# Loading the input in pairs of chunks in an attention kernel that TensorE bounds

**Profile.** How to read it: one execution, slowest core, us unless ns; L and a number is a source line. 1 busy time by engine, 2 the same in 40 slices (tenths; PEclk the granted TensorE clock), 3 DMA queues, 4 the chain that set the end, 5 groups by cost and what they waited for, 6 DMA issues and landing times.

```text
span 1422.1 us, 29272 instructions
## 1 busy us (share of the span) xinstructions
PE 1377.9 (97%) x10964; PEld 1071.7 (75%) x10964; DVE 992.0 (70%) x2242; ACT 885.9 (62%) x2278; POOL 473.3 (33%) x391
## 2 busy tenths in 40 slices
PE   3889999999999999999999999999999999999998
PEld 2778777777777777777777777777777777777764
DVE  5557867677686776867677686776867677675476
ACT  2456666656666666666656666666666656666664
POOL 2553333324333333333324333333333324333100
PEclk9999999999999999999999999999999999999999
DMA  6788998989999898998989888998998989876678
GB/s 207 148 175 182 208 204 198 211 199 204 205 200 214 192 222 194 207 209 195 213 199 212 202 195 213 185 228 195 208 211 193 213 195 218 197 161 146 139 169 202
DMA packets 637181, 279.80 MB, mean 197 GB/s; under 512 B 570992, under 2 KB 571248, under 8 KB 637040
## 3 DMA queue, kind: packets, MB, share of 16 engines
q1 hardware_dynamic: 635680, 277.66, 87.8%
q10 hardware_dynamic: 1360, 0.27, 0.1%
HBM read 68.16 MB, written 67.11 MB: 95 GB/s over the span
## 4 chain that ended last, share of the span: by engine, by line
PE 86%; ACT 1%; DVE 1%; issue 0%; ACTq 0%; DVEq 0%
PE ps L700 7%; PE ps L702 7%; PE ps L701 7%; PE ps L717 7%; PE ps L719 7%; PE ps L718 7%; PE ps L682 7%; PE ps L683 7%; PE ps L684 7%; PE ps L663 7%; PE ps L665 7%; PE ps L664 7%; PE ps L732 0%; PE ps L733 0%; PE ps L734 0%; ACT ps L349 0%
## 5 line engine op out<-in xcount | busy, mean ns | idle before, releaser
L305 POOL TENSOR_TENSOR xsp<-xn,xsp 128x1024 f16<-128x1024 f32 x128 | 272.1, 2126 | 719.2 <-ACT xsp L333 719.2
L358 ACT ACTIVATE late<-ps,rden 128x256 f16<-128x256 f32 x512 | 214.5, 470 | 258.1 <-DVE rden L547 258.1
L539 DVE SCALAR_TENSOR_TENSOR klo<-ps,khi 128x512 f16<-128x512 f32 x256 | 177.0, 691 | 245.7 <-ACT khi L339 245.3
L663 PE MATMUL ps<-wkh,xsp 128*128 128x256 f16 x1024 | 280.5, 274 | 12.1 <-POOL xsp L305 12.1
L682 PE MATMUL ps<-xt,khi 128*128 128x258 f16 x1024 | 280.8, 274 | 8.0 <-DVE klo L539 5.7
L684 PE MATMUL ps<-xt,klo 128*128 128x258 f16 x1024 | 281.8, 275 | 0.0
L700 PE MATMUL ps<-by,xsp 128*128 128x256 f16 x1024 | 278.8, 272 | 2.7 <-DVE late L553 2.7
L664 PE MATMUL ps<-wkl,xsp 128*128 128x256 f16 x1024 | 280.5, 274 | 0.0
L665 PE MATMUL ps<-wkh,xsp 128*128 128x256 f16 x1024 | 280.4, 274 | 0.0
L683 PE MATMUL ps<-xt,khi 128*128 128x256 f16 x1024 | 279.7, 273 | 0.0
L702 PE MATMUL ps<-by,xsp 128*128 128x256 f16 x1024 | 279.1, 273 | 0.0
(11 more groups left out here) (101 smaller groups left out, 1808.9 us busy)
## 6 DMA issues: line engine op xcount, KB each, us to landing
xs<-in_x SPq DMA_DIRECT2D x128, 512.0 KB, 4.5
out<-xs SPq DMA_DIRECT2D x127, 512.0 KB, 3.2
xt<-xsp SPq DMA_TRANSPOSE x128, 4.9
late<-late SPq DMA_TRANSPOSE x120, 4.6
late<-in_L_conv_w_qkv SPq DMA_DIRECT2D x1, 768.0 KB, 5.3
out<-xs SPq DMA_DIRECT2D x2, 256.0 KB, 3.0
late<-in_L_conv_w_proj ACTq DMA_DIRECT2D x1, 256.0 KB, 5.5
by<-bx SPq DMA_TRANSPOSE x16, 4.9
```

The lines of the kernel that those rows point to most:

```text
L663: T.matmul(k_out, x_hi[:, h, at], wkh[:, h, :], start=(h == 0), stop=False)
```

**Starting point.**

| what | value |
|---|---|
| median of 3 runs | 1424.74 us (1422.83 to 1425.78) |
| the profiled execution | 1423.89 us, span 1422.1 us |
| busy TensorE, VectorE, ScalarE, GpSimd | 1377.9, 992.0, 885.9, 473.3 us |
| TensorE busy in 0 to 60 us | 32.02 us |
| TensorE busy in 60 to 200 us | 133.64 us |
| TensorE busy in 400 to 1000 us | 600.00 us |
| DMA share in 400 to 1000 us | 0.92 |
| granted TensorE clock, mean | 0.997 of full speed |

**Reference program.**

```python
def ref(x, w_qkv, w_proj, bn_gamma, bn_beta, bn_mean, bn_var):
    xf = x.reshape(B, C, N)                      # x here: _gn(x), N = 4096
    qkv = jnp.einsum('oc,bcn->bon', w_qkv, xf)
    qkv = qkv.reshape(B, C, 3, N).transpose(0, 3, 1, 2)
    q = jax.nn.relu(qkv[..., 0])
    k = jax.nn.relu(qkv[..., 1])
    v = qkv[..., 2]                              # and a column of ones
    kv = jnp.einsum('bnc,bnv->bcv', k, v)
    out = jnp.einsum('bnc,bcv->bnv', q, kv)
    out = out[..., :-1] / (out[..., -1:] + EPS)
    y = jnp.einsum('oc,bcn->bon', w_proj, out.transpose(0, 2, 1))
    scale = bn_gamma / jnp.sqrt(bn_var + BN_EPS)
    y = (y - bn_mean[:, None]) * scale[:, None] + bn_beta[:, None]
    return y.reshape(B, C, H, W)
x = x + ref(_gn(x), ...)
```

**Patch.** From chunk 12 on, two neighbouring chunks are loaded by one transfer of 1 MB, issued in every second (even) slot. Chunks 0 to 11 are loaded singly, all ahead of the first slot (before, 11 of them were). The buffer keeps the rows of a pair side by side, so that a channel's 1024 pixels are contiguous in SBUF. The statistics of a pair are taken in the two halves of the odd slot behind the load; in slot 0 those of chunks 8 and 10 stand in the first half, and those of 9 and 11 in the second.

```diff
+    PAIRS = 4
+    SINGLE = LEAD + 1
-        xs = sb("xs", [P, XR, H, CH])
+        xs = sb("xs", [P, XR // 2, H, 2 * CH])
+        def xs_of(g):
+            return xs[:, g // 2 % (XR // 2), :, g % 2 * CH:(g % 2 + 1) * CH]
...
             def load(g):
                 b, j = divmod(g, NCH)
-                if g >= XR:
-                    sp.wait_ge(s_store, 16 * (g - XR + 1))
                 if g >= LOADS:
                     sp.wait_ge(s_load[g % LOADS], 16 * (g // LOADS))
-                sp.dma_start(xs[:, g % XR], xd[b, :, :, bass.ds(j * CH, CH)]).then_inc(s_load[g % LOADS], 16)
+                sp.dma_start(xs_of(g), xd[b, :, :, bass.ds(j * CH, CH)]).then_inc(s_load[g % LOADS], 16)
+
+            def load_pair(g):
+                b, j = divmod(g, NCH)
+                n = (g - SINGLE) // 2
+                if g >= XR:
+                    sp.wait_ge(s_store, 16 * (g - XR + 2))
+                if n >= PAIRS:
+                    sp.wait_ge(s_pair[n % PAIRS], 16 * (n // PAIRS))
+                sp.dma_start(xs[:, g // 2 % (XR // 2)], xd[b, :, :, bass.ds(j * CH, 2 * CH)]
+                             ).then_inc(s_pair[n % PAIRS], 16)
...
-            for g in range(LEAD):
+            for g in range(SINGLE):
                 load(g)
...
-                if i == 0 and s + LEAD < NC:
-                    load(s + LEAD)
+                if i == 0 and s % 2 == 0 and SINGLE <= s + LEAD - 1 < NC:
+                    load_pair(s + LEAD - 1)
...
             def channel_stats(g):
-                dve.wait_ge(s_load[g % LOADS], 16 * (g // LOADS + 1))
-                for h in range(H):
-                    V.bn_stats(bst[:, h, g % NCH, :], xs[:, g % XR, h, :]).then_inc(s_bst, 1)
+                if g < SINGLE:
+                    dve.wait_ge(s_load[g % LOADS], 16 * (g // LOADS + 1))
+                else:
+                    n = (g - SINGLE) // 2
+                    dve.wait_ge(s_pair[n % PAIRS], 16 * (n // PAIRS + 1))
+                for h in range(H):
+                    V.bn_stats(bst[:, h, g % NCH, :], xs_of(g)[:, h, :]).then_inc(s_bst, 1)
...
                     if s == 0 and i == 0:
                         vectors()
                         channel_stats(NCH)
+                        channel_stats(NCH + 2)
                         projection_lo()
                     if s == 0 and i == 1:
                         channel_stats(NCH + 1)
+                        channel_stats(NCH + 3)
...
-                    if i == 1 and s + LEAD - 1 < NC:
-                        channel_stats(s + LEAD - 1)
+                    if s % 2 == 1 and SINGLE <= s + LEAD - 2 + i < NC:
+                        channel_stats(s + LEAD - 2 + i)
```

More of the change, by code:

```diff
@@ L168, in attention_program @@
         s_set = sem("s_set")
+        s_pair = [sem(f"s_pair{k}") for k in range(PAIRS)]
         s_load = [sem(f"s_load{k}") for k in range(LOADS)]
@@ L225, in store @@
                         sp.wait_ge(s_out, H * g + h + 1)
-                        sp.dma_start(od[b, :, h, bass.ds(j * CH, CH)], xs[:, g % XR, h]).then_inc(s_last, 16)
+                        sp.dma_start(od[b, :, h, bass.ds(j * CH, CH)], xs_of(g)[:, h]).then_inc(s_last, 16)
                     return
@@ L230, in store @@
                     sp.wait_ge(s_store, 16 * g)
-                sp.dma_start(od[b, :, :, bass.ds(j * CH, CH)], xs[:, g % XR]).then_inc(s_store, 16)
+                sp.dma_start(od[b, :, :, bass.ds(j * CH, CH)], xs_of(g)).then_inc(s_store, 16)
             def turn_x(g):
@@ L299, in normalise @@
                 for h in range(H):
-                    nc.gpsimd.tensor_scalar(xn[:, h, :], xs[:, g % XR, h, :], gneg[:, b % 2, h:h + 1],
+                    nc.gpsimd.tensor_scalar(xn[:, h, :], xs_of(g)[:, h, :], gneg[:, b % 2, h:h + 1],
                                             grstd[:, b % 2, h:h + 1], ALU.add, ALU.mult).then_inc(s_xn, 1)
@@ L342, in add_bias @@
                 for h in range(H):
-                    A.activation(xs[:, g % XR, h, :], xs[:, g % XR, h, :], ACT.Identity,
+                    A.activation(xs_of(g)[:, h, :], xs_of(g)[:, h, :], ACT.Identity,
                                  bias=obias[:, h:h + 1], scale=1.0).then_inc(s_xb, 1)
@@ L562, in finish @@
                 dve.wait_ge(s_xb, u + 1)
-                V.scalar_tensor_tensor(xs[:, g % XR, h, :], ps[:, 6 + h, :], oscale[:, h:h + 1],
-                                       xs[:, g % XR, h, :], ALU.mult, ALU.add).then_inc(s_out, 1)
+                V.scalar_tensor_tensor(xs_of(g)[:, h, :], ps[:, 6 + h, :], oscale[:, h:h + 1],
+                                       xs_of(g)[:, h, :], ALU.mult, ALU.add).then_inc(s_out, 1)
             def sums_out(b):
```

**After the run.** Change in run time: +2.3%.

The changed kernel takes 1457.38 us (median of 4 runs, 1455.7 to 1458.84), the kernel before beside it 1423.9 us. The ratio is 1.0233, 95% interval 1.0214 to 1.0252: about 33 us slower. The profiled executions span 1454.2 us against 1422.1 us, 32.1 us more.

What follows compares the result with a forecast made beforehand. The prediction took TensorE to bound the kernel where the change acts. Its sum was 1424.7 us before, plus 1.4 at the start and 0.5 for VectorE's waits, about 1426.5 us, with a range of 1421.5 to 1438.

Steps and rivals of the forecast that it cites:

- TensorE bounds the kernel, and the change can only make it wait: Whole kernel, TensorE busy for all of 400 to 1000 us: moved transfers or vector work cannot make it faster.
- A pair lands in 6 to 7 us in a gap of 4 to 5: Odd slots: a pair lands later than VectorE wants its first chunk, so VectorE stands 1 to 3 us every second slot.
- It catches up within the pair: VectorE's idle 1.4 us per half and PSUM double buffers absorb its waits, leaving 0 to 2 us on the path.
- At the start, one chunk's statistics move up: Start: one chunk's statistics come half a slot earlier, ahead of the second low half of the keys; plus 1.4 us.
- The strongest way to a slower time: Pairs land later, behind two transposes; TensorE loses 0.3 us in each of 58: about 1444 us; slower by over 0.2%: 0.32.

**Why the prediction was wrong.**

The change made the kernel 33 us slower (1457.38 against 1423.9 us). The main cause: VectorE wants a pair one slot after its issue, and a 1 MB pair, all of which must land before either chunk may be used, then often isn't there; TensorE has to wait for what VectorE does behind it. With the statistics asked for half a slot later and everything else left as changed, the kernel took 1425.34 us.

The prediction was 1426.5 us, at most 1438, with most of the chance on no difference.

- *TensorE bounds the kernel, and the change can only make it wait.* Right. The span grew by 32.1 us, and TensorE's busy sum only from 1377.9 to 1383.8 us, so that 26.2 us of it are waiting.
- *A pair lands in 6 to 7 us in a gap of 4 to 5, so VectorE stands 1 to 3 us in every second slot.* Right in mechanism and in the mean: landing took 6.1 us, and from 200 to 1250 us there were 40 waits that sum to 65.7 us, 1.6 us each. The gap is no constant: in the kernel before, the next slot's first transpose left 3.8 us behind the load of 604.98 us, and 4.8 to 6.0 us behind the next three loads.
- *It catches up within the pair, so almost all of it is off the path: 0 to 2 us (0.5 in the sum).* This step failed: the steady part cost about 16.4 us (measured by beginning with pairs only at chunk 24: 1440.43 against 1424.06 us). The slack was read as an average over 75 halves, and waits of at most 1.4 us are indeed free: with the pair issued earlier at each image boundary, 28 of them were left from 200 to 1250 us, and TensorE was busy throughout. But they are not alike. In the first slot of each image SyncE issues one more transpose ahead of the pair, which so leaves about 3 us later; the 12 waits behind it between 200 and 1250 us were 2.8 to 4.7 us long, the 28 others there at most 1.7. And right behind that stands a place where TensorE has no second buffer: the product writes the PSUM bank of the latest output, and waits for VectorE to finish that output, which stands behind both statistics. TensorE waited there 16.9 us in 13 places, against once, for 1.6 us, in the kernel before. With the pair issued ahead of that transpose, and nothing else altered, it waited there once again, for 1.6 us.
- *At the start, one chunk's statistics move up: plus 1.4 us.* The term is about right, for TensorE's first wait for the low half of the keys grew from 3.6 to 5.1 us; and the kernel that asks later and keeps this move is 1.3 us slower than the one before, which agrees, though that remainder was not tried alone. What failed is that it was taken for the whole of the start, whose loss was 17.0 us (1457.38 less 1440.43). The slot of 10.5 us and its gap were read in the middle of the run. In the start a slot is about 5.3 us, so a pair, with a median of 6.1 us, can't land in one: VectorE waited 6.36 us for the first pair and 6.63 us for one at the first image boundary, with the keys that TensorE wanted behind it. Asking half a slot later brought nearly all of that back too.
- *The strongest way to a slower time: VectorE's delay goes through to TensorE by 0.3 us in each of 58 pairs, about 1444 us.* The direction was right, and so was its reason, that the pair leaves behind transposes; the distribution was wrong: nothing at most pairs, 0.6 to 1.6 us at nearly every image boundary, and several us in the first slots. Spread evenly it looked unlikely; the places where it could not be absorbed were not looked for.

Bunching the bytes was not the cause. Two loads of 512 KB in the place of each pair, in the same slots and with the same statistics, took 1427.25 us. The transfers did gain by size (one pair in 6.1 us, two singles of 4.5 us each before), and the packets fell from 637181 to 621404, but no transfer set the pace, and so nothing came of it.

The Trainium skill, DMA: Bandwidth & Descriptors, Rules for kernel authors, asks for transfers of at least 1 MiB for the most bandwidth, and also says: "Issue the DMA early, do compute, wait on its semaphore late". The runs here agree with the second: with each 1 MB transfer in its slot, moving the wait half a slot later took 32 us off. The first agrees with the times to landing, 6.1 us for 1 MB against 4.5 us for half as much, but the kernel's time did not gain by it.

**What to carry to other kernels.**

Joining two loads delays the first half to the landing of both; before doing so, compare the time from issue to landing with the time from issue to the first wait, at the shortest slot (the start) and in the slot where most stands ahead in the queue, not at the mean one. Slack read from an average of idle time must be checked against the places where the bounding engine has no second buffer. If larger transfers are wanted all the same, move the wait along with the issue.

**What the runs showed of the hardware.**

A load of twice the size took 6.1 us to land and not twice 4.5, on a queue whose engines were 0.90 busy.

TensorE pays for a long wait beyond its length. After the wait of 5.15 us at the start its matmuls of 256 columns began 0.21 us apart for 4.7 us, and then 0.11 us apart, as its timeline in the changed kernel shows:

```profile
43.58 0.40 PE L702 MATMUL ps<-xt,khi 128*128 128x258 f16 x1 [5.15 <-DVE klo L557]
43.77 0.42 PE L703 MATMUL ps<-xt,khi 128*128 128x256 f16 x1
...
48.26 0.27 PE L684 MATMUL ps<-wkl,xsp 128*128 128x256 f16 x1
48.37 0.27 PE L685 MATMUL ps<-wkh,xsp 128*128 128x256 f16 x1
```

That is the lower of the clock's two levels, 1.2 GHz, half of 2.4; the granted clock there, from 44 to 48 us, was 0.50 of full speed. In the kernel before, the wait at this place was 3.63 us, and the matmuls behind it began 0.21 us apart for 3.4 us. From 30 to 130 us a matmul took 0.125 us of busy time in the changed kernel (81.76 us for 652) against 0.121 before (90.60 for 750), at a granted clock of 0.89 against 0.97. By this estimate about 3 us of the start's loss are slower matmuls. Most of the rest is waiting: TensorE's idle time from 30 to 200 us grew from 10.2 to 20.8 us. From 200 to 1250 us the granted clock was 1.00 in both kernels, so the steady loss is not one of the clock.
